# Loads, copies and statistics of the first turns rearranged, scores issued in one run, the gate sum 128 wide

**Trace summary.** How to read it: one execution, slowest core, us unless ns; L and a number is a source line. 1 busy time by engine, 2 the same in 40 slices (tenths; PEclk the granted TensorE clock), 3 DMA queues, 4 the chain that set the end, 5 groups by cost and what they waited for, 6 DMA issues and landing times. The chain is left out here.

```text
span 1646.9 us, 40014 instructions
## 1 busy us (share of the span) xinstructions
PE 1541.1 (94%) x12564; PEld 1402.8 (85%) x12565; DVE 1139.6 (69%) x2708; ACT 939.4 (57%) x2280; POOL 823.0 (50%) x760
## 2 busy tenths in 40 slices
PE   4789999999999999799999999999899889999995
PEld 3689999999999999689998989988888768888884
DVE  4877777877777777577777777778877674333453
ACT  3567777777777777344444444444356666654442
POOL 2578888887888887322222222222155663722221
PEclk8799999999999999799999999999999899999998
DMA  6111111111111112120000000000011432422453
GB/s 193 52 63 46 45 45 45 52 60 45 45 45 45 45 45 75 33 84 8 7 6 6 13 6 6 6 6 8 7 40 40 138 105 75 130 67 66 152 169 126
DMA packets 67669, 92.72 MB, mean 56 GB/s; under 512 B 7818, under 2 KB 56334, under 8 KB 67600
## 3 DMA queue, kind: packets, MB, share of 16 engines
q1 hardware_dynamic: 57904, 72.55, 14.6%
q0 software_dynamic: 6816, 16.86, 2.9%
q10 hardware_dynamic: 2880, 2.43, 0.4%
HBM read 59.67 MB, written 33.97 MB: 57 GB/s over the span
## 5 line engine op out<-in xcount | busy, mean ns | idle before, releaser
L1774 POOL TENSOR_TENSOR p<-p,rden 128x512 f32<-128x512 f32 x128 | 131.2, 1046 | 365.4 <-DVE rden L1628 365.3
L1114 POOL TENSOR_TENSOR t<-t 128x384 f32<-128x384 f32 x128 | 154.2, 1214 | 48.3 <-DVE t L921 48.2
L2140 DVE TENSOR_TENSOR hT_lo<-ring,hT_hi 128x512 fp32r<-128x512 f32 x78 | 53.9, 691 | 161.6 <-ACT hT_hi L2052 158.3
L2218 POOL DMA_INDIRECT ys_dram<-y_out,idx_at x78 | 77.8, 997 | 170.7 <-ACT y_out L2064 159.1
L667 PE MATMUL ring<-wa_lo,xT_hi 128*128 128x384 f32 (+2 forms) x320 | 125.6, 393 | 19.4 <-ACT qkT L819 13.9
L699 PEld LDWEIGHTS ring<-v,aT 128*128 128x128 f32 x1024 | 124.7, 194 | 2.1 <-DVE yT_lo L944 1.1
L699 PE MATMUL ring<-v,aT 128*128 128x65 f32 x1024 | 123.3, 274 | 1.2 <-ACT aT L798 0.9
L1517 ACT COPY pT<-ring 128x512 f32<-128x512 f32 x128 | 69.1, 592 | 96.3 <-PE ring L1409 96.2
L1120 POOL TENSOR_TENSOR f_sb<-var_y,pow_half 128x8 f32<-128x8 f32 x64 | 113.2, 1769 | 9.4 <-DVE var_y L951 9.4
L668 PE MATMUL ring<-wa_hi,xT_lo 128*128 128x384 f32 (+2 forms) x320 | 114.8, 359 | 0.0
L669 PE MATMUL ring<-wa_hi,xT_hi 128*128 128x384 f32 (+2 forms) x320 | 114.7, 358 | 0.0
(11 more groups left out here) (249 smaller groups left out, 5359.1 us busy)
## 6 DMA issues: line engine op xcount, KB each, us to landing
gate_all<-gate_dram SPq DMA_DIRECT2D x32, 512.0 KB
in<-xs_dram SPq DMA_DIRECT2D x78, 129.0 KB, 2.1
xs_dram<-zero_row SPq DMA_DIRECT2D x26, 258.0 KB, 4.3
pair<-ys_dram SPq DMA_DIRECT2D x20, 256.0 KB, 3.0
in<-in_ctx SPq DMA_DIRECT2D x16, 256.0 KB, 2.7
w_raw<-in_w SPq DMA_DIRECT2D x8, 512.0 KB, 5.6
x_sb<-in_x SPq DMA_DIRECT2D x1, 3840.0 KB, 19.9
xs_dram<-zero_row SPq DMA_DIRECT2D x26, 129.0 KB, 4.4
```

The lines of the kernel that those rows point to most:

```text
L1114: nc.gpsimd.tensor_tensor(t1[j][:], t1[j][:], t2[j][:], ALU.add).then_inc(rope_added, 1)
L1774: nc.gpsimd.tensor_tensor(p_sb[i][:], p_sb[i][:], rden[:, i, :].rearrange("p (h o) -> p h o", o=1).to_broadcast([P, 4, P]), ALU.mult).then ...
```

**Old kernel.**

| what | value |
|---|---|
| measured, median of 3 | 1648.28 us (1648.09 to 1649.49) |
| profiled execution, its own time | 1648.62 us |
| span in its profile | 1646.9 us |
| granted TensorE clock, whole span | 0.972 of full speed |
| PE busy | 1541.1 us (94%) |
| DVE busy | 1139.6 us (69%) |
| ACT busy | 939.4 us (57%) |
| POOL busy | 823.0 us (50%) |
| PE busy from 0 to 20, 20 to 40, 40 to 60, 60 to 80 us | 9.23, 8.62, 13.12, 17.10 us |
| PE busy from 100 to 120 us | 15.89 us |
| PE busy from 120 to 650 us | all of it |
| PE clock from 20 to 40 us | 0.66 |

**Task.**

```python
x = x + attn(layernorm(x), w_attn, w_proj, ln_w)       # x: (32, 128, 256) f32
x = x + xattn(layernorm(x), ctx, ctx, w_q, w_k, w_v, w_o)
x = x + ffn(layernorm(x), gate_w, w1, w2)              # 8 experts, top 2

def attn(x, w_attn, w_proj, ln_w):                     # 16 q heads, 8 k and v heads, head size 64
    qkvg = x @ w_attn                                  # q 1024, k 512, v 512, gates 8 columns
    log_g = log_sigmoid(6.906768 + gates)
    q, k = rope(q), rope(k)                            # k and v repeated over 2 q heads
    log_G = cumsum(log_g, axis=time)
    s = q @ k.T / 8
    logits = 2 * log(abs(s) + 1e-30) + log_G[t] - log_G[s]
    a = where(causal, exp(logits - max(logits)), 0)
    y = (a @ v) / (sum(a) + 1e-6)
    y = (y - mean(y)) / sqrt(var(y) + 1e-9) * ln_w     # per head
    return y @ w_proj
```

**Patch.** The load of x is cut in four: sequences 0 and 1 first, 2 to 5 behind w_attn, 6 to 13 behind the first gate load (w_proj before them), 14 to 31 behind the second. The statistics follow these parts: 2 to 5 in turn -1, 6 to 13 in turn 0, 14 to 31 in turn 1, none in turn 2. In turns -1 and 0 ScalarE copies q and k before it makes the decay. The row of sequence 2 is normalised before w_proj is scaled. In every turn TensorE issues both groups of scores and then the first two groups of transposes. The tile of the log gates is 128 columns wide, zero beyond the eighth, and the gate sum that has it as stationary operand writes 128 rows.

```diff
--- before.py
+++ after.py
@@ -526,7 +526,7 @@
         az = sb("az", [P, 8])
         ez = sb("ez", [P, 8])
         sp = sb("sp", [P, 8])
-        lg = sb("lg", [P, 8])
+        lg = sb("lg", [P, P])
         gate_row = sb("gate_row", [P, 8])
         gate_col = sb("gate_col", [8, P])
         decay = [sb(f"decay_{i}", [P, 8, P]) for i in range(2)]
@@ -548,7 +548,7 @@
         first_bn6_done, first_bn2_done, first_vpe_done, first_rstd_done = (
             sem(f"first_{n}_done") for n in ("bn6", "bn2", "vpe", "rstd"))
         c_free = sem("c_free")
-        x_in = [sem("x_in0"), sem("x_in1")]
+        x_in = [sem(f"x_in{n}") for n in range(4)]
         w_in = [sem(f"w_in_{n}") for n in ("qk0", "qk1", "qk2", "qk3", "v")]
         wp_in, tab_in, lnw_in, clear_seen = sem("wp_in"), sem("tab_in"), sem("lnw_in"), sem("clear_seen")
         const_done, const_step = sem("const_done"), sem("const_step")
@@ -567,7 +567,7 @@
         y_done, sq_done, var_done, f_done, yn_done = (sem(n) for n in ("y_done", "sq_done", "var_done", "f_done", "yn_done"))
         yT_hi_done, yT_done, x_added = sem("yT_hi_done"), sem("yT_done"), sem("x_added")
 
-        x_parts = [(0, 2), (2, 10), (10, 20), (20, B)]
+        x_parts = [(0, 2), (2, 6), (6, 14), (14, B)]
 
         w_parts = [slice(0, RC + 8), *(slice(RC * j + 8, RC * j + RC + 8) for j in range(1, 4)), slice(VA, VA + KC)]
         part_of = {"qk0": 0, "qk1": 1, "qk2": 2, "qk3": 3, "v": 4}
@@ -617,8 +617,11 @@
             w_cols = w_attn.rearrange("(k p) n -> p k n", p=P)
             for n in range(5):
                 sp_.dma_start(stage[:, :, w_parts[n]], w_cols[:, :, w_parts[n]]).then_inc(w_in[n], 16)
-            sp_.dma_start(wp_stage, w_proj.rearrange("(k p) n -> p k n", p=P)).then_inc(wp_in, 16)
-            sp_.dma_start(x_sb[:, 2:B, :], xv[:, 2:B, :]).then_inc(x_in[1], 16)
+            def load_x(n):
+                part = slice(*x_parts[n])
+                sp_.dma_start(x_sb[:, part, :], xv[:, part, :]).then_inc(x_in[n], 16)
+
+            load_x(1)
 
             for it in jobs.turns(sp_, LOOP):
                 if it.has("gsum"):
@@ -632,6 +635,11 @@
                         sp_.wait_ge(decay_raw, it.at(1, 1))
                         sp_.sem_inc(gate_seen, 1)
                     sp_.dma_start(gate_all[:], gate_dram.rearrange("(o h) s -> o h s", o=1).to_broadcast([P, 8, P])).then_inc(gate_in, 16)
+                if it.rep == -1:
+                    sp_.dma_start(wp_stage, w_proj.rearrange("(k p) n -> p k n", p=P)).then_inc(wp_in, 16)
+                    load_x(2)
+                if it.rep == 0:
+                    load_x(3)
                 if it.rep == 1:
 
                     sp_.wait_ge(wp_done, 1)
@@ -724,8 +732,8 @@
             def gate_sums(it):
                 bank = it.start(pe, "gsum")
                 pe.wait_ge(lg_done, it.at(1, 2))
-                nc.tensor.matmul(bank[0:8, P:2 * P], lg[:], until[:], start=True, stop=True)
-                nc.tensor.matmul(bank[:, 0:8], until[:], lg[:], start=True, stop=True).then_inc(ring_filled, 1)
+                nc.tensor.matmul(bank[:, P:2 * P], lg[:], until[:], start=True, stop=True)
+                nc.tensor.matmul(bank[:, 0:8], until[:], lg[:, 0:8], start=True, stop=True).then_inc(ring_filled, 1)
 
             def qk_part(it, j):
                 cols = w_parts[j]
@@ -743,11 +751,9 @@
                     last.then_inc(ring_filled, 1)
                 if cur:
                     scores(it, 0)
+                    scores(it, 1)
                 if rows:
                     turn_rows(it, 0)
-                if cur:
-                    scores(it, 1)
-                if rows:
                     turn_rows(it, 1)
                 if nxt:
                     pe.wait_ge(xT_done, it.at(1, 2))
@@ -895,10 +901,13 @@
                 if it.rep == B - 1:
                     act.wait_ge(cross_raw_in, 48)
                     sh.split_cross_hi(act, 0)
+                if nxt and it.rep > 0:
+                    take_decay(it)
                 if nxt:
-                    take_decay(it)
                     for j in range(4):
                         take_qk(it, j)
+                if nxt and it.rep <= 0:
+                    take_decay(it)
                 if it.rep == 0:
                     act.wait_ge(wp_scaled, 1)
                     nc.scalar.copy(wp_hi[:], wp_stage).then_inc(wp_hi_done, 1)
@@ -1052,7 +1061,7 @@
                     if it.rep >= 0:
 
                         dve.wait_ge(gate_row_done, it.at(1, 1))
-                    nc.vector.scalar_tensor_tensor(out=lg[:], in0=z[:], scalar=0.0, in1=sp[:], op0=ALU.min,
+                    nc.vector.scalar_tensor_tensor(out=lg[:, 0:8], in0=z[:], scalar=0.0, in1=sp[:], op0=ALU.min,
                                                    op1=ALU.subtract).then_inc(lg_done, 1)
                     rope(it, 1, "qk1")
                 if cur:
@@ -1085,19 +1094,21 @@
                 if rows and it.rep < B:
                     for g in range(4):
                         spread(it, 1, g)
-                if it.rep == 0:
-                    dve.wait_ge(x_in[1], 16)
-                if 0 <= it.rep <= 2 and it.m is None:
-                    statistics(*x_parts[it.rep + 1], 2, 6 + 6 * it.rep)
+                if 0 <= it.rep <= 1:
+                    dve.wait_ge(x_in[it.rep + 2], 16)
+                    statistics(*x_parts[it.rep + 2], 2, 12 + 6 * it.rep)
                 if cur:
                     weigh(it, 3)
+                if it.m is None and it.rep <= 0:
+                    dve.wait_ge(rstd_done, it.rep + 2)
+                    normal_x(it, 2)
                 if it.rep == 0:
                     dve.wait_ge(wp_in, 16)
                     dve.wait_ge(lnw_in, 16)
                     nc.vector.tensor_scalar(wp_stage, wp_stage, lnw_sb[:, 0:1], float(HD) ** 0.5, ALU.mult, ALU.mult).then_inc(wp_scaled, 1)
-                if it.m is None and it.rep <= 0:
-                    dve.wait_ge(rstd_done, it.rep + 2)
-                    normal_x(it, 2)
+                if it.rep == -1:
+                    dve.wait_ge(x_in[1], 16)
+                    statistics(*x_parts[1], 2, 6)
                 if it.m is None and it.rep == 2:
                     dve.wait_ge(rstd_done, 4)
 
@@ -1135,13 +1146,14 @@
             nc.gpsimd.memset(ident[:], 0.0).then_inc(const_step, 1)
             nc.gpsimd.memset(zero_row[:], 0.0).then_inc(const_step, 1)
             nc.gpsimd.memset(until[:], 1.0).then_inc(const_step, 1)
+            nc.gpsimd.memset(lg[:], 0.0).then_inc(const_step, 1)
             nc.gpsimd.memset(pow_half[:], -0.5).then_inc(const_step, 1)
             nc.gpsimd.memset(den_eps[:], 1e-6 * DEN_SCALE).then_inc(const_step, 1)
             for v in v_sb:
                 nc.gpsimd.memset(v[:], 1.0).then_inc(const_step, 1)
             for first, n in zip(sh.first_seq, sh.seqs):
                 nc.gpsimd.iota(sh.token[:, :, first:first + n], [[n * P, 2], [P, n]], base=0, channel_multiplier=1).then_inc(const_step, 1)
-            pool.wait_ge(const_step, 9)
+            pool.wait_ge(const_step, 10)
             nc.gpsimd.iota(zero_row[:, D:D + 1].bitcast(I32), [[0, 1]], base=2 * B * P, channel_multiplier=0).then_inc(const_step, 1)
             nc.gpsimd.affine_select(out=ident[:], in_=ident[:], compare_op=ALU.not_equal, fill=1.0, base=0,
                                     pattern=[[-1, P]], channel_multiplier=1).then_inc(const_step, 1)
...
@@ -1171,10 +1183,10 @@
                 if nxt:
                     rope_add(it, 2)
                     rope_add(it, 3)
-                if 0 <= it.rep <= 2 and it.m is None:
-                    x_rstd(it.rep + 1)
                 if nxt:
                     hide(it)
+                if it.rep == -1:
+                    x_rstd(1)
                 if rows:
                     if out:
 
@@ -1184,6 +1196,8 @@
                     scale_rows(it, 2)
                 if rows:
                     normalise(it, 1, 1)
+                if 0 <= it.rep <= 1:
+                    x_rstd(it.rep + 2)
                 if cur:
                     scale_rows(it, 3)
                 if it.rep == B:
```

More of the change, by code:

```diff
@@ L1150, in _ @@
                                     pattern=[[1, P]], channel_multiplier=-1).then_inc(const_step, 1)
-            pool.wait_ge(const_step, 12)
+            pool.wait_ge(const_step, 13)
             pool.sem_inc(ident_done, 1)
```

**After the run.** The kernel now needs 1.8% less time.

The changed kernel takes 1618.80 us, the median of 4 runs (1617.14 to 1620.64), against 1648.18 us of the kernel before (4 runs, 1647.09 to 1649.49). The ratio is 0.9822, with an interval from 0.9805 to 0.9839: 29.4 us less.

A forecast was written before the change was run, and what follows sets the result against it. TensorE was taken to bound self-attention from about 120 us on, waits the first turns. Savings: 8.5 + 1.5 + 4 - 1 + 1.5 + 14 = 28.5 us, so 1619.8 us; predicted 1620 us, range 1611 to 1631.

The forecast's parts named there:

- Turn -1, forecast 8.5 us: First turn: gate store no longer queued behind 3.8 MB of x, q and k copies first; 8.5 us off.
- Turn 0, forecast 1.5 us: Second turn: TensorE's 2.4 us wait for xn at sequence 2's row goes, ScalarE takes some back; 1.5 us off.
- Turn 1, forecast a loss of 1 us: 18 sequences of statistics at once, not 10: 2.7 us more on VectorE, about 2 us slack; costs 1 us.
- Turn 3, forecast 4 us and some clock: TensorE's 4.0 us xT_lo wait behind the last 12 sequences' statistics goes; start's slow-clock work may become fast, 1.5 us.
- Steady turns, forecast 14 us in 30 turns: Half of 9.4 us score entries, 3.6 us of exits and 5.9 us before the gate sum's load go; 14 us counted.
- 17.75 us: Length the forecast gave a self-attention turn from about 120 us on, with TensorE busy all the time.
- The way to the other side: Statistics and later transposes push VectorE and ScalarE onto TensorE's path, 1 us each turn: 1653 us; chance slower 0.02.

**Why the prediction was right, point by point.**

**The cause of the 29.4 us.** (Turns are counted from -1, which only prepares the first sequence.) It has two halves. About 14.4 us come from the changes that act in every turn of self-attention, where TensorE is nearly always busy and now switches the form of its stationary operand less often: with the order of the scores and the width of the gate sum both put back, the kernel took 1633.15 us in place of 1618.80. About 15 us come from the first turns, 14.4 us by that same kernel's lead over the one before at the start of turn 4. There TensorE waited less: for the copies of q and k 2.6 us instead of 13.9, and for the low half of a row 2.5 us instead of 5.4, with the 4.0 us behind the last statistics gone. The forecast had 14 and 14.5 us, 1620 us in all. That both halves fit so well is in part luck: some terms were too large and others too small, as the points below show.

**Turn -1, forecast 8.5 us: right in size (8.8 us in the trace), its mechanism only half told.** The forecast charged the whole delay to the gate store queued behind 3.8 MB of x, and named the copies of q and k put first without a price. The store did lose it, 9.45 us from its issue to the load's before and 1.3 us after; before, x had landed at 25.27 us and the gate load was issued at 25.18. The Trainium skill, page "DMA: Bandwidth & Descriptors", section "Queues, rings and completion order", says that a DMA engine takes the descriptors of a ring in order; the trace agrees: the 4 KB were through only when x was. But with only the loads put back the kernel took 1623.63 us, so that costs 4.8 us and not 8.5. What reached TensorE before was the decay made ahead of the copies of q and k: late gates held the copies, the copies held the PSUM banks, and the banks held the v projection, for 8.82 us before and 0.56 us after. Copies first cut that chain even with late gates (scores at 27.18 us, not 35.18), and early gates cut it even with the decay first (27.49 us). With only the copies put back the kernel took 1619.94 us, 1.1 us more and inside the spread. Either part alone gives most of the early start of turn 0. Both put back together was not run; the kernel before, which has both, is the nearest to it.

**Turn 0, forecast 1.5 us: the step did not happen, another gain stood in for it.** TensorE's wait for the row of sequence 2, 2.4 us, was to go, because VectorE no longer scales w_proj before it makes the row. It stayed: 2.41 us before, 2.58 after. The row still stands behind 3.0 us of statistics and the last weighing on VectorE, and TensorE now comes for it sooner. The changed kernel still gained 3.1 us in the turn. Of that 2.2 us is TensorE's wait for the copies of q and k in this turn, which is gone. Some of the rest is the clock: the same 32 score instructions took 3.16 us before and 2.32 us after, the granted clock from 20 to 40 us was 0.66 and then 0.84. How far all this varies by itself is seen in the kernel with the last statistics put back into turn 2, which is the same up to there and starts turn 1 3.5 us later. The move of the row ahead of the scaling was not tried alone.

**Turn 1, forecast a loss of 1 us: 1.3 us in the trace**, with the same caution. The 18 sequences of statistics ran 5.97 us, and TensorE waited 1.12 us for xT_lo, the low half of the row, behind them.

**Turn 3, forecast 4 us and some clock: right, 6.3 us in the trace, of which 0.5 us is the gain of any steady turn.** The statistics of the last 12 sequences and a wait for their roots stood between turns 2 and 3 on VectorE, and TensorE waited 4.01 us. After such a gap it ran slow for a while, a 384-column product in 0.52 us instead of 0.34, with a granted clock of 0.50 from 106.2 to 109.0 us, the lower level, 1.2 GHz. With the last 18 sequences put back into that place the kernel took 1628.70 us, 9.9 us more: TensorE waited 7.67 us, and turn 3 grew by 10.3 us. That run holds more statistics there than the kernel before did, 18 sequences and not 12, so its 9.9 us is not the gain of this part; the gain is nearer the 6 us of the traces less the 1.3 us lost in turn 1.

**Steady turns, forecast 14 us in 30 turns: right in sum (14.4 us measured, 0.50 us a turn and 13.4 us in 27 turns by the trace), the terms off both ways.** By the stretches of the trace the new order of scores saves 0.35 us a turn, where the forecast counted 0.28 (0.16 for an entry into the 64-row form and 0.12 for an exit). The gate sum at full width saves 0.17 us a turn, where it counted 0.20. The pieces: 0.09 us before the first gate sum, 0.04 in it, and 0.055 us in the product with w_proj, which does not touch the gates. The last goes with the form in each kernel run here (2.96 us with the 8-column form, 2.90 with the wide one) and is not explained. The 0.22 us of idle time before the second gate sum's load was not what could be saved: the stretches around it shrank by 0.13 us. Put back one at a time, the order cost 6.6 us and the width 7.3, both at once 14.4. Of the 7.3 us the steady turns explain 4.6; the rest lies in the first turns, where executions differ by as much, and stays open. That the order saves 0.35 us in its stretch and yet costs less than 10 us is the price of the wait told below, and of 2.9 us that the kernel with the old order made up before cross-attention in its traced execution, which no run explains. The Trainium skill, page "TensorEngine Tiling (Array Packing)", section "Key Properties", says that changing the tiling mode drains TensorE; the trace agrees for the 64-row scores, in that about 0.18 us went with each of the two switches removed.

**A reading that was wrong.** The forecast said that a steady turn takes 17.75 us. It is 19.36 us. 17.75 us is about the stretch from the second group of scores of one turn to the first of the next (17.69 us in one turn); the sum did not use it.

**The way to the other side did not come.** The fear was that later transposes would put VectorE or ScalarE on TensorE's path in every turn, by 1 us each. The time of 1618.80 us rules that out. There is such a wait, but a small one: the transposes of yn (the normalised rows) need a PSUM bank that VectorE's rotation (rope) of the second part of q and k frees. With both steady changes in, the stretch before them is 0.256 us, with the old order of scores 0.150 us. The faster turn thus gives back 0.1 us, of 0.6.

**What to carry to other kernels.**

On a saturated TensorE, look for the operands of odd shape (here 64 rows, 8 columns) that stand alone between full ones, and bring them together or pad them: each switch was a tenth or two of a microsecond in every turn here, and that was half of the gain. In a prologue, ask of each wait not only why its data is late but what else has been queued behind it in an engine's program order; a cheap reordering can hide a late transfer. One-time work such as statistics cost little (about 1 us) in a turn where nothing waited for its result, and 10 us where a wait followed it at once and the clock fell too. And before you count a wait as gone, ask what else its producer has to do first: if the consumer only comes sooner, the wait stays.

**What the runs showed of the hardware.**

- In every kernel with the 8-column stationary operand in the gate sum, the run of 24 products with w_proj later in the same turn takes 2.96 us, in every kernel with the 128-column one 2.90 us. No cause was found.
- Between self-attention and cross-attention the changed kernel's traced execution took 2.0 to 2.5 us more than all others (19.2 us for 16.7 to 17.2). No run settles why, and it may belong to that execution alone.
- The first 50 us of two kernels that are the same up to there differed by 3.5 us in one execution each, while the stretch of scores and first transposes in a steady turn repeats within 0.01 us.
